# Flow attention: new instruction orders on TensorE and VectorE, four element-wise jobs on ScalarE

### Which function is being tuned?

```python
h = layernorm(x)
q, k, v = heads(h @ Wq + bq), heads(h @ Wk + bk), heads(h @ Wv + bv)
q, k = sigmoid(q), sigmoid(k)
normal = arange(L) + 1
sink_incoming   = normal / einsum('bhld,bhld->bhl', q + EPS, cumsum(k) + EPS)
source_outgoing = normal / einsum('bhld,bhld->bhl', k + EPS, cumsum(q) + EPS)
conserved_sink   = einsum(..., q + EPS, cumsum(k * source_outgoing) + EPS) / normal
conserved_source = einsum(..., k + EPS, cumsum(q * sink_incoming) + EPS) / normal
sink_allocation = sigmoid(conserved_sink)
cs = exp(conserved_source)
source_competition = cs / cumsum(cs) * normal
out = causal_dot_product(q * sink_incoming / normal, k, v * source_competition) * sink_allocation
x1 = x + out @ Wo + bo
x = x1 + ffn_layers(layernorm(x1))
```

### Which lines change?

The two orders are laid out anew. hn and the normalised x1 are made by ScalarE as rstd * x + off, where GpSimd makes off = 0 - mean * rstd with two more small operations; the odd q is a scaled copy on ScalarE, read from q itself and no longer from its copy; the exponential is ScalarE's.

```diff
 # TensorE, step
                     pe.wait_ge(S["s_masked"], u)
                     scores(0, 0)
-                    pe.wait_ge(S["x1_done"], u)
-                if front:
-                    if middle:
-                        pe.wait_ge(S["v_kept"], v + 1)
-                    pe.wait_ge(S["hT_low"], t + 1)
-                    v_stage(t)
-                if back:
                     scores(0, 1)
...
-                    cs_stage(u)
                 if middle or back:
                     rT_stage()
+                if back:
+                    cs_stage(u)
+                    pe.wait_ge(S["x1_done"], u)
+                if front:
+                    if middle:
+                        pe.wait_ge(S["v_kept"], v + 1)
+                    pe.wait_ge(S["hT_low"], t + 1)
+                    v_stage(t)
                 if back:
                     kt_stage(u)
...
+                if back:
+                    values(u, 1)
+                    state_stage(u)
                 if middle:
                     head_sums(v, 1, 0, "prod2", "sums2")
                 if back:
-                    values(u, 1)
-                    state_stage(u)
-                if front:
-                    head_sums(t, 0, 4, "prod1", "sums1")
-                if back:
                     if front:
                         pe.wait_ge(S["v_kept"], t + 1)
                     wo_stage(u)
+                if front:
+                    head_sums(t, 0, 4, "prod1", "sums1")
 # ScalarE
+            def apply_in(t):
+                act.wait_ge(S["off_in"], t + 1)
+                if t > 0:
+                    act.wait_ge(S["hT_ps"], t)
+                for b in range(B):
+                    a = nc.scalar.activation(hn[:, b], x[:, b, t, :], ACT.Identity, bias=off[:, 0, b:b + 1], scale=rstd[:, 0, b:b + 1])
+                a.then_inc(S["hn_in"], 1)
+            def apply_x1(u):
+                act.wait_ge(S["off_x1"], u + 1)
+                for b in range(B):
+                    a = nc.scalar.activation(x[:, b, u, :], x1[:, b], ACT.Identity, bias=off[:, 1, b:b + 1], scale=rstd[:, 1, b:b + 1])
+                a.then_inc(S["x_normed"], 1)
...
                     nc.scalar.copy(k_tok[:]...).then_inc(S["kt_kept"], 1)
+                    if u >= 1:
+                        apply_x1(u - 1)
...
                     a.then_inc(S["qk_sig"], 1)
+                if t + 1 < nt:
+                    apply_in(t + 1)
...
                     if back:
+                        act.wait_ge(S["st_ps"], 2 * u + 2)
+                    nc.scalar.activation(q_odd[:]..., qk[:, v % 2, 0:DC]..., ACT.Copy, scale=odd).then_inc(S["q_odd_done"], 1)
+                    if back:
                         act.wait_ge(S["o_ps"], 2 * u + 2)
-                        act.wait_ge(S["q_odd_done"], v)
                     nc.scalar.copy(qk_back[:]..., qk[:, v % 2]...).then_inc(S["qk_copied"], 1)
+                    act.wait_ge(S["cs_added"], v + 2)
+                    act.wait_ge(S["comp_done"], v)
+                    nc.scalar.activation(cs[:], cons[:, 1], ACT.Exp).then_inc(S["cs_done"], 1)
 # VectorE, step (removed: both tensor_scalar of the normalisations with their waits for rstd, and q_odd)
                 if back:
+                    mask_scores(u, 0)
                     ... rcs, comp ...
-                    mask_scores(u, 0)
+                if more:
+                    norm_in(t + 1)
                 ... weighted, scans(v, 1) ...
+                if back:
+                    mask_scores(u, 1)
                 ... products(v, 1), vb ...
                 if back:
-                    mask_scores(u, 1)
-                if more:
-                    norm_in(t + 1)
-                if back:
                     keep_o(u, 0)
+                    keep_o(u, 1)
                 ... scans(t, 0), products(t, 0), cons ...
-                    keep_o(u, 1)
                 ... s_new ...
+                if back:
+                    ... x1 = psum + x, now also after x_normed of tile u-1 ...
+                if back:
+                    norm_x1(u)
                 ... recip, recip_n, r_q, fac ...
-                    ... q_odd, x1 ...
                 if more:
                     low(t + 1)
-                ... second layernorm ...
 # GpSimd
                 nc.gpsimd.tensor_tensor(rstd[:, i], ve[:, i], mhalf[:], ALU.pow).then_inc(S["rstd_" + tag], 1)
+                pool.wait_ge(S["rstd_" + tag], t + 1)
+                nc.gpsimd.tensor_tensor(mr[:, i], mv[:, i, :, 0], rstd[:, i], ALU.mult).then_inc(S["mr_" + tag], 1)
+                pool.wait_ge(S["mr_" + tag], t + 1)
+                nc.gpsimd.tensor_tensor(off[:, i], zero[:], mr[:, i], ALU.subtract).then_inc(S["off_" + tag], 1)
...
-                    pool.wait_ge(S["cons_done"], v + 1)
+                    pool.wait_ge(S["cs_done"], v)
                     pool.wait_ge(S["cs_cum"], v)
-                    pool.wait_ge(S["comp_done"], v)
                     nc.gpsimd.tensor_tensor(cs_sum[:], cs_sum[:], cs[:], ALU.add).then_inc(S["cs_added"], 1)
-                    pool.wait_ge(S["cs_added"], v + 2)
-                    nc.gpsimd.tensor_tensor(cs[:]..., euler[:], cons[:, 1]..., ALU.pow).then_inc(S["cs_done"], 1)
```

More of the change, by code:

```diff
@@ L187, in flow_block @@
         mhalf = sb("mhalf", [P, 2])
-        euler = sb("euler", [P, B * FH])
         stats = sb("stats", [P, 2, B, 6])
@@ L193, in flow_block @@
         rstd = sb("rstd", [P, 2, B])
+        mr = sb("mr", [P, 2, B])
+        off = sb("off", [P, 2, B])
+        zero = sb("zero", [P, B])
         hn = sb("hn", [P, B, D])
@@ L225, in flow_block @@
         x1 = sb("x1", [P, B, D])
-        names = """in_const in_raw w_high w_ready reset stats_in mv_in ve_in rstd_in hn_in hT_ps hT_high
+        names = """in_const in_raw w_high w_ready reset stats_in mv_in ve_in rstd_in mr_in off_in hn_in hT_ps hT_high
             hT_low qk_ps v_ps qk_sig v_kept cum1 carry1 prod1 sums1 recip1 recip_n1 rT_ps rT_kept
@@ L231, in flow_block @@
             o_kept s_ps s_masked s_added qk_copied q_odd_done fac_ps fac_spread wo_ps bo_added x1_done
-            stats_x1 mv_x1 ve_x1 rstd_x1 x_normed""".split()
+            stats_x1 mv_x1 ve_x1 rstd_x1 mr_x1 off_x1 x_normed""".split()
         S = {n: sem(n) for n in names}
@@ L409, in step @@
                     scores(0, 0)
+                    scores(0, 1)
+                if middle:
+                    pe.wait_ge(S["recip_n1"], v + 1)
+                if back:
+                    pe.wait_ge(S["fac_done"], u + 1)
+                    pe.wait_ge(S["qk_sig"], t if front else nt)
+                if middle or back:
+                    rT_stage()
+                if back:
+                    cs_stage(u)
                     pe.wait_ge(S["x1_done"], u)
@@ L418, in step @@
                     v_stage(t)
-                if back:
-                    scores(0, 1)
-                if middle:
-                    pe.wait_ge(S["recip_n1"], v + 1)
-                if back:
-                    pe.wait_ge(S["fac_done"], u + 1)
-                    pe.wait_ge(S["qk_sig"], t if front else nt)
-                    cs_stage(u)
-                if middle or back:
-                    rT_stage()
                 if back:
@@ L467, in step @@
                     pe.wait_ge(S["st_kept"], 2 * u + 2)
-                if middle:
-                    head_sums(v, 1, 0, "prod2", "sums2")
                 if back:
@@ L472, in step @@
                     state_stage(u)
-                if front:
-                    head_sums(t, 0, 4, "prod1", "sums1")
+                if middle:
+                    head_sums(v, 1, 0, "prod2", "sums2")
                 if back:
@@ L492, in _ @@
             act.wait_ge(S["in_const"], NCONST)
+            def apply_in(t):
[10 more added lines that the diff above has]
+                a.then_inc(S["x_normed"], 1)
+            apply_in(0)
             def step(t, front, middle, back):
@@ L530, in step @@
                     if back:
+                        act.wait_ge(S["st_ps"], 2 * u + 2)
+                    nc.scalar.activation(q_odd[:].rearrange("p c b n -> p (c b n)"), qk[:, v % 2, 0:DC].rearrange("p c b n -> p (c b n)"),
+                                         ACT.Copy, scale=odd).then_inc(S["q_odd_done"], 1)
+                    if back:
                         act.wait_ge(S["o_ps"], 2 * u + 2)
-                        act.wait_ge(S["q_odd_done"], v)
                     nc.scalar.copy(qk_back[:].rearrange("p g b n -> p (g b n)"), qk[:, v % 2].rearrange("p g b n -> p (g b n)")).then_inc(S["qk_copied"], 1)
+                    act.wait_ge(S["cs_added"], v + 2)
+                    act.wait_ge(S["comp_done"], v)
+                    nc.scalar.activation(cs[:], cons[:, 1], ACT.Exp).then_inc(S["cs_done"], 1)
             def with_weights(t, front, middle, back):
@@ L539, in _ @@
             run(with_weights)(act)
+            apply_x1(nt - 1)
         @block.vector
@@ L549, in norm_stats @@
```

(36 more changed lines are left out.)

### What did one profiled run look like?

How to read it: one execution, slowest core, us unless ns; L and a number is a source line. 1 busy time by engine, 2 the same in 40 slices (tenths; PEclk the granted TensorE clock), 3 DMA queues, 4 the chain that set the end, 5 groups by cost and what they waited for, 6 DMA issues and landing times.

```text
span 1948.8 us, 36607 instructions
## 1 busy us (share of the span) xinstructions
PE 1793.1 (92%) x13690; PEld 1522.3 (78%) x13690; DVE 1423.7 (73%) x3880; ACT 873.9 (45%) x1994; POOL 567.9 (29%) x463
## 2 busy tenths in 40 slices
PE   4889989988669999999999998999999999999996
PEld 3777777777558888888888887888888888888885
DVE  3687877877557777777777778777777777777772
ACT  1111111111135556556656555556556556556552
POOL 0234334334212232322232322222323322323321
PEclk8697887888678999999999999999999999999998
DMA  6000000000111000000000001110000000000000
GB/s 191 19 12 12 7 12 12 7 12 12 30 40 36 4 5 4 4 5 4 4 4 5 4 5 50 46 50 15 15 22 15 15 22 14 15 22 15 15 22 23
DMA packets 46191, 40.14 MB, mean 21 GB/s; under 512 B 11260, under 2 KB 44048, under 8 KB 46016
## 3 DMA queue, kind: packets, MB, share of 16 engines
q1 hardware_dynamic: 44928, 36.76, 6.2%
q10 hardware_dynamic: 1088, 1.05, 0.2%
HBM read 25.22 MB, written 8.39 MB: 17 GB/s over the span
## 4 chain that ended last, share of the span: by engine, by line
PE 57%; DVE 8%; issue 5%; ACT 1%; POOL 1%; DMA 0%; POOLq 0%; DVEq 0%; SPq 0%
PE psum L1154 12%; PE psum L1076 11%; PE psum L1164 9%; PE psum L1102 6%; PE psum L1130 6%; PE psum L1137 5%; PE psum L1109 3%; PE psum L1092 2%; PE psum L1116 2%; DVE t L1461 1%; DVE t L1462 1%; DVE kT L1490 1%; DVE r_wide L1525 1%; DVE hid L1568 1%; ACT gate L1371 1%
## 5 line engine op out<-in xcount | busy, mean ns | idle before, releaser
L1683 POOL TENSOR_TENSOR rn<-ss,mhalf 128x8 f32<-128x8 f32 x64 | 162.6, 2541 | 713.5 <-DVE ss L1475 713.5
L1343 ACT ACTIVATE probs<-probs,nmax,rn 128x256 f32<-128x256 f32 x512 | 300.3, 588 | 137.6 <-DVE nmax L1510 137.6
L1076 PE MATMUL psum<-wqkv,hT 128*128 128x512 f32 x1152 | 304.6, 410 | 4.8 <-DVE hT L1441 4.8
L1154 PE MATMUL psum<-h2T,w 128*128 128x256 f32 (+1 forms) x2112 | 284.8, 289 | 1.4 <-DVE h2T L1562 1.4
L1154 PEld LDWEIGHTS psum<-h2T,w 128*128 128x128 f32 (+1 forms) x2112 | 261.0, 188 | 8.6 <-issue 5.3
L1076 PEld LDWEIGHTS psum<-wqkv,hT 128*128 128x128 f32 x1152 | 211.0, 192 | 57.2 <-issue 10.4
L1502 DVE CUSTOM_DVE_ANT_0 probs<-psum,mask 128x256 f32<-128x256 f32 x512 | 195.6, 419 | 45.5 <-PE psum L1102 45.5
L1568 DVE SCALAR_TENSOR_TENSOR hid<-psum,b,gate 128x256 f32<-128x256 f32 x192 | 92.5, 482 | 167.7 <-ACT gate L1371 167.7
L1164 PE MATMUL psum<-w,hid 128*128 128x256 f32 (+1 forms) x768 | 194.1, 397 | 1.2 <-DVE hid L1568 1.2
L1164 PEld LDWEIGHTS psum<-w,hid 128*128 128x128 f32 (+1 forms) x768 | 136.2, 190 | 57.2 <-issue 42.1
L1371 ACT ACTIVATE gate<-psum,b 128x256 f32<-128x256 f32 x192 | 91.3, 475 | 197.7 <-PE psum L1154 188.2
(11 more groups left out here) (145 smaller groups left out, 3258.5 us busy)
## 6 DMA issues: line engine op xcount, KB each, us to landing
raw<-in_wqkv SPq DMA_DIRECT2D x3, 1536.0 KB, 7.5
x<-in_x SPq DMA_DIRECT2D x32, 128.0 KB, 2.1
tab<-in_tables SPq DMA_DIRECT2D x2, 2048.0 KB, 11.3
x_scratch<-f_x SPq DMA_DIRECT2D x16, 256.0 KB, 2.1
x1t<-x_scratch SPq DMA_DIRECT2D x16, 256.0 KB, 4.0
out<-x SPq DMA_DIRECT2D x16, 256.0 KB, 3.7
hs<-x SPq DMA_DIRECT2D x64, 63.5 KB
raw<-in_w SPq DMA_DIRECT2D x4, 640.0 KB, 5.4
```

The costliest lines, as they stand in the source:

```text
L1076: mm = nc.tensor.matmul(psum[:, bank, :], hT[:, b, a, c, 1 - c:1 - c + P], wqkv[:, m, c, j * INNER:(j + 1) * INNER], start=(n == 0), stop= ...
L1154: mm = nc.tensor.matmul(psum[0:n, UP_BANK[r], g * 256:(g + 1) * 256], w1[:, m, c, f0:f0 + n], h2T[:, a, c, :], start=(k == 0), stop=(k == 5))
L1343: a = nc.scalar.activation(one, one, ACT.Exp, bias=nmax[:, h:h + 1], scale=rn[:, b, h:h + 1], accum_out=psm[:, h:h + 1])
L1683: nc.gpsimd.tensor_tensor(rn[:, b, HEADS:2 * HEADS], ss[:, b, HEADS:2 * HEADS], mhalf[:, 0:HEADS], ALU.pow).then_inc(rnorm_k, 1)
```

### What were the times without the change?

| | |
|---|---|
| median of 3 runs | 1940.42 us (1938.86 to 1944.3) |
| profiled execution, its own time | 1950.59 us |
| span of the profiled execution | 1948.8 us |
| busy in the span: TensorE, VectorE, ScalarE, GpSimd | 92%, 73%, 45%, 29% |
| busy from 180 to 480 us (300 us of steady steps): TensorE, VectorE, ScalarE, GpSimd | 265.3, 240.9, 50.1, 113.1 us |
| granted TensorE clock in five stretches of 60 us from 180 on | 0.86, 0.83, 0.83, 0.88, 0.84 |
| granted TensorE clock from 660 to 1948 us | 0.99 |

### What happened to the run time?

The edit saved 3.7% of the run time.

The changed kernel takes 1868.6 us (median of 4 runs, 1864.04 to 1874.97) against 1939.64 us (4 runs): ratio 0.9634, 95% interval 0.9596 to 0.9672, or 71 us less. That is 1.4 us under the lower end of the forecast range. The two profiled executions lie further apart, 1950.59 and 1864.04 us: the one of before is longer than all its timed runs, the one of after the fastest of its four. One execution of the runs further down, of 7908.32 us with half of the masking left out, lies far outside all others and is not counted.

What follows compares the result with a forecast made beforehand. The prediction took VectorE to bound the flow-attention step: 27.65 less 3.76 is 23.9 us; allowing for new waits, 3.6 us less in 14 steps gives 50 us. It forecast 1,890 us, range 1,870 to 1,920.

Steps and rivals of the forecast that it cites:

- the step before is 27.65 us: Flow stage: one steady step, 239.26 to 266.91, taken as base; 3.6 us less in each of 14 steps, 50 us.
- filling and draining the pipeline about cancel: Ends of the flow stage: small gains at the drain and a longer first chain to hn about cancel.
- VectorE bounds the step: Flow-attention steps: outside its hand-offs with TensorE, VectorE hardly rests and sets the step of 27.65 us.
- 3.76 us less on VectorE make the step 23.9 us: VectorE's chain: normalisations 0.82 and 0.82, odd q 0.48, rstd waits 1.64 us a step go; 27.65 becomes 23.9 us.
- ScalarE takes the jobs and the table loads unseen: ScalarE idles most of the step, so moved jobs and two table loads of 1.28 us a step count as hidden.
- The forecast way to be slower: At the step's seam TensorE waits 3 us or more for ScalarE: 29 us a step, about 1,960 us; slower 0.05.

### Why was the prediction right in direction and too small?

**The main cause.** The changed kernel is 71 us faster because TensorE nearly stops waiting in the 14 full steps of the flow stage, and by that also keeps more of its clock. Over 13 steps of the traces its idle time falls from 3.30 to 0.95 us a step and its busy time, for the same matmuls, from 25.83 to 22.94 us (granted clock 0.84 to 0.93). That waits cost clock is shown by two runs with useless matmuls put into a wait: with fourteen transposes ahead of the second head sums the kernel before gained 18 us (clock 0.84 to 0.91), with five at the same place the changed kernel gained some 14 us (0.93 to 0.98; ratio 0.9563 against 0.9634, the intervals just touch). The parts of the change need each other. With the four jobs on ScalarE and the old orders the kernel takes 1922.27 us, ratio 0.9885 (22 us gained); with the new orders and the two normalisations left on VectorE 1913.7 us, ratio 0.9853 (29 us). With everything but the exponential, which stays on GpSimd, it takes 1920.74 us, ratio 0.9886 (22 us). The new orders with no job moved were not run.

**That the step before is 27.65 us: this step of the sum failed.** The sum took one step of 27.65 us as the base, 3.6 us less in each of 14 steps, 50 us in all. The 13 steps average 29.13 us in the trace and lost 5.24 us each, 68 us. Seven of them are short, 27.53 to 27.81 us. In the other six, up to 32.80 us, the projection behind the second head sums ran at half clock and took 3.6 to 3.8 us; in the seven short ones it took 1.97:

```profile
240.52 1.97 PE L391 MATMUL f_psum<-f_wo,f_oT 128*128 128x256 f32 x8
...
269.80 3.76 PE L391 MATMUL f_psum<-f_wo,f_oT 128*128 128x256 f32 x8
```

The prediction saw the clock fall in its rows, 3.58 us where the same sixteen matmuls took 1.95, and put no term for it in the sum. Its step, read from one power on GpSimd to the next, ends at 266.91, where the half clock has just begun; from one x1 to the next the same stretch took 31.07 us.

**That filling and draining the pipeline about cancel: this failed too.** The first x1 comes 15.8 us earlier in the trace. Of these, 11.2 are the third step (35.9 to 24.7 us from transposes to transposes), which the sum counted among its 14 at 3.6: before, it ran at half clock for much of its length after a wait of 6.2 us. The drain gains 0.8 us.

How the miss of 21 us divides between the two is not settled. The traces differ by 86.7 us where the medians differ by 71, and one traced execution of each kernel cannot say where the excess belongs. If all of it lies in the 13 steps, they lost some 53 us, 4.0 each, and the start is the larger miss (an estimate from these sums).

**That VectorE bounds the step: not by the amount of its work.** The prediction held that VectorE hardly rests; it was busy 23.5 us of the mean step of 29.13. With TensorE's gap before the second head sums filled by useless transposes the clock rose from 0.84 to 0.91 and yet no step came under 27.49 us (27.53 before), so TensorE's speed did not set that floor. But with the four jobs taken off VectorE and the old orders kept, six of 13 steps still took 27.51 to 27.53 us, and TensorE still stood 15.2 us in 240 us in front of the first head sums (15.3 before), because it waited there for the masking of the scores, which stood behind the products. That points to a floor set by the order; that it is this hand-off is read from the waits, and no run changed it alone.

**That 3.76 us less on VectorE make the step 23.9 us: the number came out by luck.** The two instructions of each normalisation overlap, so that by the rows they took 0.74 and 0.73 us a step and not 0.82; the sum of the rows is 3.6. And the changed step averages 23.89 us, but not as a shortened VectorE chain: it started from 29.13, and it has 21.5 us of TensorE work at full clock, 0.6 to 1.5 us of idle time, and the clock's falls. With half of the masking left out, 2 us less on VectorE a step, the kernel took 1877.7 us, no faster; so TensorE's work and clock bound it now.

**That ScalarE takes the jobs and the table loads unseen: right.** TensorE waited for the copied q and k 0.4 us once in ten steps. The forecast way to be slower, a wait at this seam that costs clock as well, is real, but belongs to the old engine: with the exponential on GpSimd TensorE waits up to 1.9 us for it, and the mean step is 4.2 us longer. The Trainium skill, "ScalarE: Activation LUTs", section "Table sets: the hidden batching unit", lists the exponential and the sigmoid in different sets; the trace agrees, with 11 and 9 loads of 1283 ns in 240 us.

### What carries over to other kernels?

When two engines pass work back and forth, taking work off one or reordering both may each gain little: here the moves under the old orders gave 22 us, the new orders with two of the four jobs moved 29, and the whole 71. Look at each wait of the engine that should bound the stage, and ask of each whether its releaser is short of time or merely stands late in its order. Take the time of a step from the mean of many steps and not from one, look at the steps that fill the pipeline by themselves, and where waits cost clock give the clock a term of its own.

### What did the runs show of the hardware?

Short waits cost clock. In the changed kernel TensorE stands some 0.56 us before the second head sums in a step, and in nine of 13 steps the granted clock falls to 0.50 within a few us. Stretches of 2 us around such a wait, which ended at 272.52 (start and end, length, busy us of TensorE, its weight loads, VectorE, ScalarE and GpSimd, granted clock, DMA share, GB/s):

```profile
272.00:274.00 2.00, 1.48 (x14) 1.48 (x14) 1.97 (x5) 1.30 (x3) 0.66 (x1) 1.00 0.03 8
274.00:276.00 2.00, 2.00 (x17) 1.67 (x20) 1.83 (x9) 1.97 (x4) 1.33 (x2) 0.52 0.40 131
...
280.00:282.00 2.00, 2.00 (x13) 1.83 (x13) 1.63 (x8) 0.15 (x1) 1.34 (x2) 0.77 0.02 4
282.00:284.00 2.00, 2.00 (x10) 1.72 (x10) 0.23 (x1) 1.42 (x3) 1.84 (x4) 1.00 0.00 0
```

With that wait filled by five useless transposes the clock fell in four of 13 steps, and the kernel took some 14 us less (ratio 0.9563 against 0.9634). The same wait does not always bring a fall: four of the 13 steps stayed at 1.00.

A busy TensorE can stay at half clock. In the run with the new orders and the normalisations left on VectorE, its records cover 15.84 of 16.00 us, from 112 to 128, at a clock of 0.50; the clock rose between 130 and 132 us. The Trainium skill, "TensorE: Matmul & The Clock Gate", section "What's actually happening", says that activity releases the throttle; going by the busy time of the records this stretch does not show that, and what kept the clock down is open.

A switch of ScalarE's table took 1.28 us and nothing visible beside: in the changed kernel the copy ahead of it ended at 251.49, the load ran from 251.51, the exponential started at 252.80. The Trainium skill, "ScalarE: Activation LUTs", section "What ACT_TABLE_LOAD costs", adds a drain of some 1.4 us to each switch; this trace has no room for it, and the measurement decides.
